# The output projection of a cross attention in three passes of fp16 halves instead of one fp32 product

**Profile.** One profiled execution on the slowest core, in us unless ns is written; L12 is line 12 of the kernel. 1 busy time (PEld: TensorE's weight loads), 2 busy tenths in 40 slices (PEclk: granted clock), 3 DMA queues, 4 the chain that ended last, 5 costly groups with the idle time before them and its releaser, 6 DMA issues.

```text
span 333.7 us, 6744 instructions
## 1 busy us (share of the span) xinstructions
PE 273.5 (82%) x1996; PEld 152.9 (46%) x1996; DVE 238.4 (71%) x428; ACT 147.5 (44%) x264; POOL 111.4 (33%) x179
## 2 busy tenths in 40 slices
PE   1999677866778899999999999965857775699994
PEld 1645222533344345564455355524415454457774
DVE  7689789687978775757656565555588776578885
ACT  1367577102020456456454645553339885222220
POOL 7527787500000354345335544435940000100000
PEclk9999899599987999999999999999587998589999
DMA  6400000140000051000000000000000000000001
GB/s 186 131 2 17 21 28 0 30 147 2 2 2 0 2 112 28 3 2 0 0 0 0 0 2 0 2 0 1 3 0 0 2 2 0 0 0 4 0 2 31
DMA packets 8788, 6.37 MB, mean 19 GB/s; under 512 B 1467, under 2 KB 8251, under 8 KB 8763
## 3 DMA queue, kind: packets, MB, share of 16 engines
q1 hardware_dynamic: 8091, 5.78, 6.4%
q10 hardware_dynamic: 672, 0.26, 0.3%
HBM read 5.72 MB, written 0.26 MB: 18 GB/s over the span
## 4 chain that ended last, share of the span: by engine, by line
PE 42%; DVE 25%; issue 11%; ACT 8%; POOL 8%; DMA 2%; DVEq 1%; POOLq 1%; SPq 0%; ACTq 0%
PE ps L487 4%; PE ps L824 4%; PE ps L623 4%; PE ps L488 4%; PE ps L489 4%; DVE qq L1096 3%; POOL reg L386 3%; PE ps L569 3%; DVE reg L1189 3%; PE ps L665 3%; DVE reg L1218 3%; ACT qq L974 3%; PE ps L572 3%; PE ps L667 2%; PE ps L666 2%
## 5 line engine op out<-in xcount | busy, mean ns | idle before, releaser
L386 POOL CAST reg<-reg 128x512 f16<-128x512 f32 x64 | 50.8, 794 | 106.1 <-PE ps L667 55.8
L1218 DVE TENSOR_TENSOR reg<-reg 128x512 f16<-128x512 f32 x64 | 43.9, 695 | 34.4 <-POOL reg L386 34.4
L854 ACT ACTIVATE qq<-ps 128x512 f16<-128x512 f32 (+5 forms) x50 | 33.5, 696 | 24.5 <-PE ps L715 8.5
L906 ACT ACTIVATE reg<-ps,reg 128x512 f32<-128x512 f32 x48 | 31.5, 686 | 23.0 <-DVE reg L1218 17.4
L854 ACT ACTIVATE reg<-ps 128x1024 f16<-128x1024 f32 (+2 forms) x24 | 18.1, 754 | 48.3 <-PE ps L538 34.0
L487 PE MATMUL ps<-qq,zcT 128*88 128x512 f16 (+2 forms) x80 | 31.4, 392 | 1.0 <-DVE zc L1378 0.6
L488 PE MATMUL ps<-qq,zcT 128*88 128x512 f16 (+2 forms) x80 | 31.2, 389 | 0.0
L1189 DVE TENSOR_REDUCE reg<-ps 128x1024 f32 x24 | 28.5, 1220 | 3.8 <-PE ps L572 2.8
L489 PE MATMUL ps<-qq,zcT 128*88 128x512 f16 (+2 forms) x80 | 31.1, 388 | 0.0
L569 PE MATMUL ps<-zcT,qq 128*128 x96 | 21.1, 306 | 9.0 <-DVE reg L1148 4.3
L1224 DVE SCALAR_TENSOR_TENSOR reg<-ps,reg 128x1024 f16<-128x1024 f32 x16 | 19.5, 1221 | 8.3 <-ACT reg L911 8.3
(11 more groups left out here) (212 smaller groups left out, 580.2 us busy)
## 6 DMA issues: line engine op xcount, KB each, us to landing
raw<-in_L_ffn_w SPq DMA_DIRECT2D x1, 1408.0 KB
raw<-in_ctx SPq DMA_DIRECT2D x6, 128.0 KB, 2.2
reg<-in_L_ffn_w SPq DMA_DIRECT2D x1, 704.0 KB
reg<-in_L_xattn_Wkv SPq DMA_DIRECT2D x2, 256.0 KB, 6.2
reg<-in_L_xattn_Wq SPq DMA_DIRECT2D x1, 512.0 KB, 7.2
reg<-in_L_xattn_Wkv SPq DMA_DIRECT2D x1, 512.0 KB, 8.1
wo_s<-in_L_xattn_Wout SPq DMA_DIRECT2D x1, 512.0 KB, 9.2
xs<-in_x ACTq DMA_DIRECT2D x1, 256.0 KB, 6.3
```

The lines of the kernel that those rows point to most:

```text
L386: pool.tensor_copy(ph[:, k, :], p32[:, k, :]).then_inc(s["p_hi"], 1)
L854: return act.activation(o, i, ACT.Copy)
L906: act.activation(p32[:, k, :], ps[:, k, :], ACT.Exp, bias=bias, scale=XSCALE).then_inc(s["exp_done"], 1)
L1218: dve.tensor_tensor(pl[:, k, :], p32[:, k, :], ph[:, k, :], ALU.subtract).then_inc(s["p_ready"], 1)
```

**Starting point.**

| | before |
|---|---|
| Time, median of 3 | 338.4 us |
| Profiled execution: its own time, its span | 335.42 us, 333.7 us |
| TensorE matmul busy | 273.5 us (82%) |
| VectorE busy | 238.4 us (71%) |
| ScalarE busy | 147.5 us (44%) |
| GpSimd busy | 111.4 us (33%) |
| GpSimd busy from 65 to 105 us, in each stretch of 10 us | 0.00 us |
| Mean granted clock of TensorE | 0.932 |
| The projection's matmuls, 64 records (16 a batch) | 142.8 to 231.3 us |

**Reference program.**

```python
    x = x + _L0_xattn_ref(ctx_1024, _layernorm(x, axis=-1), mask_BxS2_bk0, ...)
    x = x + _L0_attn_ref(_layernorm(x, axis=-1), ...)
    x = x + _L0_ffn_ref(_layernorm(x, axis=-1), ...)

    def _L0_xattn_ref(x, latents, mask, g1, b1, g2, b2, Wq, Wkv, Wout):
        ...
        weight = jnp.einsum('bhld,bhnd->bhln', q * scale, k * scale)
        ...
        out = jnp.einsum('bhln,bhnd->bhld', weight, v)
        out = out.transpose(0, 2, 1, 3).reshape(b, l, heads * dim_head)
        return out @ Wout
```

**Modification.** The weight `Wout` and the turned heads are each split into two fp16 halves, and the product is the sum of high by high, high by low and low by high. The weight is loaded later, behind `w1`, and split by GpSimd ahead of the attention. ScalarE writes the high half of the turned heads, and VectorE, in the new `turned_low`, the low half out of PSUM.

```diff
@@ -112,7 +112,7 @@
         th = reg[:, 2048:3072].bitcast(F16).rearrange("p (t n) -> p t n", t=2)
         tl = reg[:, 3072:4096].bitcast(F16).rearrange("p (t n) -> p t n", t=2)
         on = reg[:, 4096:4608].rearrange("p (h d) -> p h d", h=HG)
-        oT = reg[:, 4608:5632].rearrange("p (j n) -> p j n", j=NJ)
+        oT = [reg[:, c:c + 512].bitcast(F16).rearrange("p (j n) -> p j n", j=NJ) for c in (4608, 5120)]
         rT = reg[0:64, 5632:5696].bitcast(F16)
 
         pick = reg[:, 6100:7124].bitcast(F16).rearrange("p (t k g m r d) -> p t k g m r d", t=2, k=2, g=4, m=4, r=4)
@@ -122,7 +122,8 @@
         rinv = sb("rinv", [128, HG], F32)
         wv = sb("wv", [128, 2, 2, H, DH + 1], F16)
         cw = sb("cw", [128, H, 2, 2], F16)
-        wo_s = sb("wo_s", [128, NJ, D], F32)
+        wo_s = reg[:, 4224:5248]
+        wo = sb("wo", [128, 2, NJ, D], F16)
         c32 = reg[:, 6100:6100 + B * 2 * H].rearrange("p (b t h) -> p b t h", b=B, t=2)
         mall = sb("mall", [128, H], F32)
         r32 = sb("r32", [128, 2, H], F32)
@@ -171,7 +172,7 @@
 
 
         names = """mb_turned a_trh xp_done k_clear k_block qk_split q_stacked k_stacked qk_fill va_done nb_done
-            qk_32 mask_in x_in gb_in wk_in0 wk_in1 lat_scale wv_in wq_in w_split wo_in late_in ctx_in0 ctx_in1
+            qk_32 mask_in x_in gb_in wk_in0 wk_in1 lat_scale wv_in wq_in w_split wo_in wo_split oT_hi late_in ctx_in0 ctx_in1
             const_done pool_fold fl_done cnt_done meta_done mb_done seq gt_done stat_ready rs_ready
             lat_ready fill hi lo c_done c_used ctx_rs z_ready zT_fill zT_copied slab_free q_scores q_max
             r_ready rT_done rT_copied row_set sc_ready exp_done p_ready pv_done t_hi t_lo u_done on_ready
@@ -234,8 +235,6 @@
                 sp.dma_start(wkv_s[:, part], Wkv[:, part]).then_inc(s[f"wk_in{k}"], 16)
             sp.dma_start(wq_s, Wq).then_inc(s["wq_in"], 16)
             sp.dma_start(wkv_s[:, INNER:], Wkv[:, INNER:]).then_inc(s["wv_in"], 16)
-            sp.dma_start(wo_s[:], Wout.rearrange("(j p) d -> p j d", p=128)).then_inc(s["wo_in"], 16)
-
             sp.wait_ge(s["meta_done"], 1)
             _, _, pairs, _ = counts(sp)
             with sp.Fori(0, B // 2) as pair:
@@ -253,6 +252,9 @@
             sp.wait_ge(s["slab_free"], B + 2)
             sp.dma_start(w1_s, w1.rearrange("e h f -> h e f")).then_inc(s["late_in"], 16)
 
+            sp.wait_ge(s["c_done"], 1)
+            sp.dma_start(wo_s.rearrange("p (j d) -> p j d", j=NJ), Wout.rearrange("(j p) d -> p j d", p=128)
+                         ).then_inc(s["wo_in"], 16)
             for b in range(B):
                 sp.wait_ge(s["rT_copied"], b + 2)
                 for k in range(4):
@@ -377,6 +379,12 @@
                     pool.sem_inc(s["slab_free"], 1)
 
 
+            pool.wait_ge(s["wo_in"], 16)
+            high, low = [wo[:, k, :, :].rearrange("p j d -> p (j d)") for k in range(2)]
+            pool.tensor_copy(high, wo_s).then_inc(s["wo_split"], 1)
+            pool.wait_ge(s["wo_split"], 1)
+            pool.tensor_tensor(low, wo_s, high, ALU.subtract).then_inc(s["wo_split"], 1)
+
             def round_down(u):
                 for k in range(2):
                     pool.wait_ge(s["exp_done"], 2 * u + k + 3)
@@ -637,8 +645,9 @@
 
                 pe.wait_ge(s["oT_copied"], 2 * b + 3)
                 for j in range(NJ):
-                    mm = pe.matmul(ps[:, UB + 1, 0:128], oT[:, j, :], wo_s[:, j, :],
-                                   start=(j == 0), stop=(j == NJ - 1))
+                    for k, (a, w) in enumerate(((0, 0), (0, 1), (1, 0))):
+                        mm = pe.matmul(ps[:, UB + 1, 0:128], oT[a][:, j, :], wo[:, w, j, :],
+                                       start=(j == 0 and k == 0), stop=(j == NJ - 1 and k == 2))
                 mm.then_inc(s["xo_done"], 1)
 
             def scores(b, g, zT, t, u):
@@ -701,7 +710,7 @@
                         project(b - 1)
 
 
-            pe.wait_ge(s["wo_in"], 16)
+            pe.wait_ge(s["wo_split"], 2)
             latent_scores(0, 0, 0)
             batch(0, True, False)
             with pe.Fori(1, B - 1) as b:
@@ -935,9 +944,10 @@
                 act.wait_ge(s["oT_fill"], 2 * b + g + 2)
 
                 act.wait_ge(s["xo_done"], b + 1)
-                copy(oT[:, 4 * g:4 * g + 4, :].rearrange("p j n -> p (j n)"), ps[:, 6, :]
-                     ).then_inc(s["oT_copied"], 1)
-
+                copy(oT[0][:, 4 * g:4 * g + 4, :].rearrange("p j n -> p (j n)"), ps[:, 6, :]
+                     ).then_inc(s["oT_hi"], 1)
+
+            act.wait_ge(s["wo_split"], 2)
             exps(0, 0.0)
             batch(0, True, False)
             with act.Fori(1, B - 1) as b:
@@ -1212,6 +1222,14 @@
                 row = xs[:, bass.ds(b, 1), :].rearrange("p o d -> p (o d)")
                 dve.tensor_tensor(row, ps[:, 7, 0:128], row, ALU.add).then_inc(s["x1_done"], 1)
 
+            def turned_low(b, g):
+
+                dve.wait_ge(s["oT_hi"], 2 * b + g + 1)
+                heads = slice(4 * g, 4 * g + 4)
+                dve.tensor_tensor(oT[1][:, heads, :].rearrange("p j n -> p (j n)"), ps[:, 6, :],
+                                  oT[0][:, heads, :].rearrange("p j n -> p (j n)"), ALU.subtract
+                                  ).then_inc(s["oT_copied"], 1)
+
             def split(u):
                 for k in range(2):
                     dve.wait_ge(s["p_hi"], 2 * u + k + 1)
@@ -1239,6 +1257,8 @@
                     if g == 0 or not last:
 
                         split(base + n + 1)
+                    if g == 1 or not first:
+                        turned_low(*((b, 0) if g == 1 else (b - 1, 1)))
                     sums(b, g, 0)
                     if g == 0 and not first:
                         residual(b - 1)
@@ -1252,6 +1272,7 @@
             dve.wait_ge(s["x1_done"], B)
             moments(xs, GROUPS[0])
             normalise(B - 1, 1)
+            turned_low(B - 1, 1)
             rows(xs, 1, GROUPS[0]).then_inc(s["lat_ready"], 1)
             residual(B - 1)
 
```

**Outcome.** New time over old: 1.0505, so slower.

The changed kernel takes 355.69 us (median of 4 runs, 351.99 to 357.14) against 338.62 us for the kernel before: a ratio of 1.0505, with a 95% interval of 1.0446 to 1.0565. The profiled execution took 355.72 us, its span is 353.7 us, and the mean granted clock 0.892 instead of 0.932. The span before, 333.7 us, belongs to one of the quicker executions of that kernel (335.42 us), so the two traces lie 20.0 us apart where the medians lie 17.1 apart.

What follows compares the result with a forecast made beforehand. The prediction took TensorE's waits for the new subtraction in VectorE's queue to bound the kernel. Projections 7.8, turns 2.1 and end 1.7 sum to 11.6 us, less 0.6 for slack: 349.4 us, range 345.0 to 352.5.

Steps and rivals of the forecast that it cites:

- the projection's start 3.1 us late: Projections inside the attention: VectorE's subtraction, queued behind the last unit's split, lets the projection start near 174.2 instead of 171.1 us.
- the passes behind the wait: Projection on TensorE: 24 half passes over 128 columns take about 1.3 us, scaled from 512-column ones at 0.22 us.
- The saving of 0.5 us: Each projection: half passes of about 1.3 us replace full-precision passes of 1.8 us, saving 0.5 us.
- The turns to the second group of heads: TensorE waits for VectorE's low part of the sums; the subtraction ahead adds 0.7 us three times, 2.1 us.
- The end of the cross attention: Normalised rows wait for ScalarE's copy and the subtraction: 2.3 us later, less 0.6 saved in the projection, 1.7 us.
- Costs nothing: Ahead of the attention: the weight's load and GpSimd's split cost nothing, as GpSimd shows no work from 65 to 105 us.
- 0.6 for slack: Whole sum: 0.6 us taken off the 11.6 us of predicted losses.

**Why the prediction was right in direction and too small.**

**What decided the time.** The low half of the turned heads is a subtraction on VectorE, and the projection waits for it. It stood behind VectorE's subtractions for the last unit of the group (its split), and that split waits for GpSimd, which waits for TensorE's last values. With the subtraction moved one place up, ahead of that split, and nothing else changed, the kernel took 343.22 us instead of 355.69: 12.5 of the 17.1 us lost were this place in VectorE's order. The prediction named this cause and the wait of TensorE: it put the projection's start 3.1 us late; measured from the transposes, the three started 2.6, 2.9 and 2.8 us late, behind a wait of 2.7 us.

**The step that failed: the passes behind the wait were priced at full clock.** The prediction took 1.3 us for 24 half-precision passes, scaled from passes at full clock, and so 2.6 us lost for each of three projections, 7.8 in all. Measured, they lost 3.4, 4.1 and 3.7 us, 11.2 in all. The granted clock falls from 1.00 to 0.50 behind the very wait that the prediction had computed, and the passes take 2.7, 2.0 and 2.7 us (in the second the clock fell during the passes, and the scores behind them were slow as well). With twelve unused passes put into each wait, the granted clock stayed at 1.00 and the projection started just as late but took 1.51 us, with the next scores 1.35 us behind its start. The three projections then lost 6.75 us instead of 11.2, so 4.45 us were the clock; the kernel took 353.0 us, with an interval that overlaps that of the changed kernel. The Trainium skill, "TensorE: Matmul & The Clock Gate", Part 1, says that the array's clock is gated by how busy TensorE has recently been, between 1.2 and 2.4 GHz. By that rule a stall of TensorE can be paid for twice, and the trace agrees: the granted clock was 0.50 behind a slice of 2 us without a matmul.

**The saving of 0.5 us was right.** With the subtraction left out and the third pass taken with the high half, so that nothing new had to be waited for, each of the three projections inside the attention took half a microsecond less than with full-precision passes, and the kernel 339.48 us. The three passes were never the loss.

**The turns to the second group of heads.** There the head values wait for VectorE's low part of the sums, and the prediction put 0.7 us of subtraction ahead of it three times, 2.1 in all; measured 0.6 each, 1.8.

**The end of the cross attention.** The prediction said that the normalised rows would wait for ScalarE's copy and the subtraction, and that this costs 1.7 us, with 0.6 us already taken off for a cheaper projection. The chain that ended last runs exactly there, but from the last head values to the residual the stretch lost 3.5 us, since much of it ran at the lower clock: the head values took 2.8 us instead of 1.6, and the projection saved nothing but took 2.4 us instead of 1.8. In the variant with the subtraction one place earlier, putting the rows back ahead of the last subtraction gave 342.03 us instead of 343.22, with intervals that overlap, so the share of the order alone was not settled.

**"Costs nothing" was wrong for GpSimd's split of the weight.** The prediction placed it rightly in a stretch where GpSimd is idle, and stopped there. VectorE is not idle in that stretch: a subtraction of 128x32 took 2.06 us instead of 0.18 beside GpSimd's of 128x1024, TensorE waited 2.91 us instead of 1.03, and its clock fell. That stage took 10.85 us instead of 7.55; the other stages ahead of the attention were 1.1 us shorter in that trace, so 2.2 us were lost up to the attention. With the weight loaded just as late but rounded on ScalarE, and nothing left for GpSimd there, the stage took 7.55 us again. With GpSimd's subtraction exchanged for a shorter rounding it still took 10.07, since the rounding held VectorE up as well. The Trainium skill, "SBUF — State Buffer", Who interferes with whom, says that VectorE and GpSimd share a pair of ports as an exclusive lock, so that one of them blocks fully until the other's instruction ends. The trace agrees: VectorE's operation ends at 74.90 us, GpSimd's at 74.85.

The predicted sum was 11.6 us less 0.6 for slack. There was no slack to take off: the same terms came to 11.2 + 1.8 + 3.5 = 16.5 us in the traces, with 2.2 ahead of them and 1.3 behind, whose cause stays open. That makes 20.0 us between the traces; the medians lie only 17.1 apart, as the trace of the kernel before is of one of its quicker executions.

**What to carry to other kernels.**

Before an operation is given to an engine that looks free, read what stands ahead of it in that engine's own order and what that waits for; one place up or down was worth 12.5 us here, while the arithmetic that the change was about was worth 1.5 in three projections. When a sum has a stall of TensorE of some microseconds in it, price the passes behind the stall at the lower clock as well as at the full one. And idle time of GpSimd is only free where VectorE has nothing urgent: a 2 us operation on one can hold a 0.2 us operation of the other, and all that waits for it.

**What the runs showed of the hardware.**

- The same wait does not always cost the clock. Ahead of the last head values TensorE stood idle for 2.37 to 2.38 us in every trace. In the kernel before, and in the variant with the subtraction one place earlier and the rows ahead of the last subtraction, the granted clock stayed at 1.00 there and they took 1.6 us; in the six others it fell and they took 2.4 to 2.8. What decides between the two stays open.
- VectorE was held up by GpSimd in operations with one input as well as with two: with the weight's low half made by a second rounding, a 128x32 operation with a scalar took 0.90 us instead of 0.18 beside that rounding of 1.04, and ended 0.04 us behind it. In the changed kernel, a reduction out of PSUM on VectorE beside the first rounding kept its 1.21 us.
- VectorE's three normalised rows of 128x128 at the end of the cross attention took 1.74 us in the kernel before, where they began 1.2 us ahead of the end of GpSimd's fill of 128x2048, and 0.85 us in the changed kernel, where they stood behind that fill.
